# A fill on GpSimd behind each gather, and half of the last-layer matrices moved between the expert blocks

### What is the reference?

```python
h = gelu(x @ Wi[id] + bi[id]);  x = layernorm(h @ Wo[id] + bo[id] + x) * gamma[id] + beta[id]     # layer 0
h = norm_over_tokens(layernorm(x)) * film_gamma(id) + film_beta(id)                               # layer 1
gates, idx = top_k(softmax(h @ router_w), 2);  gates /= gates.sum()
y = sum over 2 chosen experts: gate * (relu(h @ exp_w1[e] + exp_b1[e]) @ exp_w2[e] + exp_b2[e]);  x = x + y
x = rotate pairs of features by (theta, phi)                                                      # layer 2
hidden = gelu(x @ down_W.T + down_b) @ expert_W[id].T + expert_b[id] + domain_emb[id]             # layer 3
x = layernorm(hidden @ up_W.T + up_b + x) * ln_gamma + ln_beta
```

### What does the change do?

A fill of a 1 x 512 tile with a wait for it is put on GpSimd behind each gather from the third on, and behind each of the sixteen row fetches of the first half. Eight of the sixteen last-layer products, and their copies on ScalarE, move to blocks 19 and 20. The logits of odd groups go to another PSUM bank, so their matmuls wait for less, and the fourth bias add on GpSimd goes behind two powers.

```diff
+        rest = sb("rest", [1, 512])
+        logits = lambda g, k: (logit_bank, inv_bank)[g % 2][:, k * E1:(k + 1) * E1]
-        m3_bank = (bank[0], bank[1], bank[2], bank[7])
+        m3_bank = (bank[0], bank[7], bank[0], bank[7])
...
# GpSimd, end of gather(n)
+                if n >= 2:
+                    pause()
+
+            def pause():
+                ch.do(g_.memset(rest[:], 0.0))
+                ch.settle()
...
-            add_bo(3)
             power(1, 1)
             power(2, 0)
+            add_bo(3)
             power(2, 1)
...
                 if i < len(first_half):
                     fetch_row(*first_half[i])
+                    pause()
                 if BL + LEAD + i < NBLK:
                     gather(BL + LEAD + i)
...
# ScalarE: two copies before the blocks, evac_m3(2) at k == 19 and evac_m3(3) at k == 20
-            for i in range(4):
+            def evac_m3(i):
                 act.wait_ge(p_m3, i + 1)
                 a_.activation(m3[0:A, GS * i:GS * (i + 1), :], m3_bank[i][0:A, :], ACT.Copy).then_inc(a_m3, 1)
+            evac_m3(0)
+            evac_m3(1)
...
# TensorE, route(g)
-                if g >= 1:
-                    pe.wait_ge(a_hrow, g)
-                    pe.wait_ge(v_top, g)
-                else:
+                if g >= 2:
+                    pe.wait_ge(v_top, g - 1)
+                if g == 0:
                     pe.wait_ge(v_pro, 5)
...
+                if g >= 1:
+                    pe.wait_ge(a_hrow, g)
...
# TensorE: experts3(0), experts3(1) before the blocks, experts3(2) at k == 19, experts3(3) at k == 20
+                for e in range(GS * i, GS * (i + 1)):
+                    last = mm(m3_bank[i][0:A, (e % GS) * D:(e % GS + 1) * D], w3[:, e, :], uwT)
+                last.then_inc(p_m3, 1)
...
             pe.wait_ge(v_exp, 1)
-            pe.wait_ge(a_m3, 5)
+            pe.wait_ge(a_gelu, NB)
```

More of the change, by code:

```diff
@@ L721, in _ @@
                     a_.activation(warm[:], ones_row[:], ACT.Gelu).then_inc(ac, 1)
+                if k == 19:
+                    evac_m3(2)
+                if k == 20:
+                    evac_m3(3)
                 if k == 37:
@@ L824, in route @@
                     pe.wait_ge(a_hT, GS * g + k + 1)
-                    last = mm(logit_bank[:, k * E1:(k + 1) * E1], hT[:, g % 2, k * P:(k + 1) * P], rw)
+                    last = mm(logits(g, k), hT[:, g % 2, k * P:(k + 1) * P], rw)
                 last.then_inc(p_logit, 1)
+                if g >= 1:
+                    pe.wait_ge(a_hrow, g)
                 for k in range(GS):
@@ L878, in _, with experts3 @@
             inverse(0)
-            pe.wait_ge(l_w3, 16)
-            for e in range(E3):
-                if e == 0:
+            def experts3(i):
+                if i == 0:
+                    pe.wait_ge(l_w3, 16)
                     pe.wait_ge(a_hT, 2 * GS)
-                if e == GS:
-                    pe.wait_ge(a_gelu, NB)
-                if e == 3 * GS:
+                if i == 1:
                     pe.wait_ge(a_hrow, 2)
-                last = mm(m3_bank[e // GS][0:A, (e % GS) * D:(e % GS + 1) * D], w3[:, e, :], uwT)
-                if e % GS == GS - 1:
-                    last.then_inc(p_m3, 1)
+                if i == 2:
+                    pe.wait_ge(a_hT, NG * GS)
+                if i == 3:
+                    pe.wait_ge(a_hrow, NG)
+                for e in range(GS * i, GS * (i + 1)):
+                    last = mm(m3_bank[i][0:A, (e % GS) * D:(e % GS + 1) * D], w3[:, e, :], uwT)
+                last.then_inc(p_m3, 1)
+            experts3(0)
+            experts3(1)
             pe.wait_ge(l_w2, 16 * (E1 + 1))
@@ L983, in _ @@
                     inverse(1)
+                if k == 19:
+                    experts3(2)
+                if k == 20:
+                    experts3(3)
                 if k == 37:
+                    pe.wait_ge(a_m3, 5)
                     pe.wait_ge(l_m3, 16)
@@ L1166, in top2 @@
                 for k in range(GS):
-                    do(v_.max(top_v[:, GS * g + k, :], logit_bank[:, k * E1:(k + 1) * E1]))
+                    do(v_.max(top_v[:, GS * g + k, :], logits(g, k)))
                 for k in range(GS):
                     ch.wait_for(before + k + 1)
-                    do(v_.max_index(top_i[:, k, :], top_v[:, GS * g + k, :], logit_bank[:, k * E1:(k + 1) * E1]))
+                    do(v_.max_index(top_i[:, k, :], top_v[:, GS * g + k, :], logits(g, k)))
                 settle()
```

### Where does the old version spend its time?

How to read it: one execution, slowest core, us unless ns; L and a number is a source line. 1 busy time by engine, 2 the same in 40 slices (tenths; PEclk the granted TensorE clock), 3 DMA queues, 4 the chain that set the end, 5 groups by cost and what they waited for, 6 DMA issues and landing times.

```text
span 292.9 us, 5741 instructions
## 1 busy us (share of the span) xinstructions
PE 203.5 (69%) x1374; PEld 181.5 (62%) x1374; DVE 105.7 (36%) x507; ACT 115.7 (39%) x367; POOL 101.7 (35%) x118
## 2 busy tenths in 40 slices
PE   7999798789984768796459450059999983083560
PEld 6999798568874667695359450059998962051330
DVE  4328977991640023740224100021140344323151
ACT  2345966434572316564036201026663553020121
POOL 3114151188187100307700777630000402743610
PEclk9999999857996559979659955558999998555555
DMA  7989967994453334354314431324453211301200
GB/s 215 320 231 272 277 175 229 281 285 128 147 168 87 76 87 126 117 123 135 97 63 135 128 99 54 51 81 136 143 153 109 82 29 45 86 23 54 56 18 18
DMA packets 40475, 37.60 MB, mean 128 GB/s; under 512 B 4482, under 2 KB 31004, under 8 KB 40444
## 3 DMA queue, kind: packets, MB, share of 16 engines
q1 hardware_dynamic: 33419, 29.32, 33.7%
q0 software_dynamic: 2496, 5.12, 7.5%
q10 hardware_dynamic: 4528, 2.81, 3.4%
HBM read 32.11 MB, written 5.11 MB: 127 GB/s over the span
## 4 chain that ended last, share of the span: by engine, by line
PE 48%; issue 15%; another core or an unknown queue 14%; DVE 7%; POOL 6%; ACT 4%; DMA 3%; ACTq 1%; POOLq 0%; DVEq 0%
PE bank L745 44%; POOL w_place L483 4%; DMA w_place<-slot_rows,slot_i 3%; PE bank L896 2%; ACT hid L668 2%; POOL rs L496 1%; DVE hot_in L1231 1%; PE bank L756 1%; DVE st L1330 1%; POOL rstd L457 1%; PE bank L828 1%; ACT gotT L658 1%; ACT h_row L584 1%; DVE xbT L1322 1%
## 5 line engine op out<-in xcount | busy, mean ns | idle before, releaser
L745 PE MATMUL bank<-w,hid 128*128 x368 | 57.9, 308 | 44.7 <-ACT gotT L658 28.9
L745 PEld LDWEIGHTS bank<-w,hid 128*128 128x128 f32 x368 | 52.0, 218 | 47.4 <-issue 47.2
L668 ACT ACTIVATE hid<-bank,small 128x128 f32<-128x128 f32 x184 | 52.6, 370 | 62.2 <-PE bank L745 43.2
L745 PE MATMUL bank<-gotT,w_now 128*128 128x128 f32 x368 | 58.0, 308 | 2.8 <-ACT gotT L658 1.0
L745 PEld LDWEIGHTS bank<-gotT,w_now 128*128 128x128 f32 x368 | 52.0, 218 | 7.8 <-issue 5.8
L1305 DVE TENSOR_TENSOR y_blk<-bank,b_tab 128x128 f32<-128x128 f32 x46 | 13.4, 291 | 119.2 <-PE bank L745 59.1
L472 POOL DMA_INDIRECT got<-h_rows,src_i x46 | 44.7, 972 | 27.9 <-issue 11.8
L483 POOL DMA_INDIRECT w_place<-slot_rows,slot_i x32 | 31.1, 971 | 23.8 <-DMA slot_rows<-y_blk 14.7
L658 ACT ACTIVATE gotT<-bank 128x128 f32<-128x128 f32 x46 | 13.0, 285 | 36.2 <-remote 27.1
L496 POOL TENSOR_TENSOR rs<-ve,minus_half 128x2 f32<-128x2 f32 (+1 forms) x6 | 4.9, 820 | 61.6 <-DVE ve L1335 61.6
L610 ACT ACTIVATE act<-bank,small 128x128 f32<-128x128 f32 x64 | 18.3, 373 | 17.7 <-PE bank L745 17.7
(11 more groups left out here) (189 smaller groups left out, 257.7 us busy)
## 6 DMA issues: line engine op xcount, KB each, us to landing
w_now<-in_exp_w SPq DMA_DIRECT2D x46, 256.0 KB
w_place<-in_l_wi SPq DMA_DIRECT2D x16, 256.0 KB, 4.3
w_place<-in_l_wo SPq DMA_DIRECT2D x16, 256.0 KB, 4.7
slot_rows<-y_blk SPq DMA_DIRECT2D x46, 64.0 KB
rows<-in_l_rows SPq DMA_DIRECT2D x16, 128.0 KB, 3.3
w<-in_exp_w SPq DMA_DIRECT2D x8, 256.0 KB
x_sb<-in_x ACTq DMA_DIRECT2D x4, 256.0 KB, 4.5
h_rows<-h_row ACTq DMA_DIRECT2D x4, 256.0 KB, 4.0
```

The source lines that it names most:

```text
L668: last = a_.activation(hid[:, n % 2, c, :], up_bank(n)[:, c * P:(c + 1) * P], ACT.Relu, bias=cols[:, bass.ds(e * FC + (R_B1 + c), 1)])
L745: return t_.matmul(out_, lhsT, rhs, start=start, stop=stop)
```

### What were the times without the change?

| | before |
|---|---|
| median of 3 runs | 295.42 us (294.54 to 295.87) |
| profiled execution | 294.64 us, span 292.9 us, mean granted TensorE clock 0.782 |
| TensorE matmul busy | 203.5 us (69%) |
| VectorE / ScalarE / GpSimd busy | 105.7 / 115.7 / 101.7 us |
| gathers (L472) | 46, mean 972 ns |
| row fetches (L483) | 32, mean 971 ns |
| DMA, mean | 128 GB/s |

### Faster or slower?

Run time went down by 16.0%.

The changed kernel takes 248.85 us (median of 10 runs, 245.81 to 251.06), the kernel before 294.43 us beside it (10 runs, 293.16 to 297.16). The ratio is 0.840, with a 95% interval of 0.835 to 0.844. The profiled execution spans 248.4 us at a mean granted clock of 0.846, against 292.9 us at 0.782.

A forecast was written before the change was run, and what follows sets the result against it. The prediction took the run of 46 expert blocks, held up by a backlog of closely spaced gathers, to bound the kernel. It summed 295.4 - 45 + 7 - 1 to about 256 us, 8 times in 10 between 243 and 279 us.

The forecast's parts named there:

- The main cause: Across the 46 expert blocks: gathers or row fetches issued by GpSimd every 1.26 us build a backlog holding up all engines.
- The feared outcome: On GpSimd: holes last as long as it issues, whatever the spacing; strings stretched 40% make 40 us 56, about 311 us.
- the later estimate: Not in the prediction; forecasts for one-column and 256-column fills supposed the backlog drains at one gather in about 1.4 us.
- up to 45 us of holes: Among the expert blocks: waits removed by the fills, 40.1 us booked to an unknown releaser plus 5.20 us to issue.
- The 7 us given back: Second half: gathers every 3.6 us against 2.1 us blocks use up the eleven-block lead before the last gathers, costing 7 us.
- The rest of the change: Matrices moved from before the first block save about 3 us, 2 us return; second logit bank, later bias add under 1.
- The matrices: Sixteen products in 7.29 us before the first block; half gone saves about 3 us, 2 us return between blocks.

### Why was the prediction right, and where its terms were off?

The forecast was 256 us, with 243 to 279 us as its range, and 248.85 us were measured.

**The main cause was named rightly.** What shortened the kernel is the time that the fills put between GpSimd's indirect DMAs: it alone brought 41.9 of the 45.6 us. The forecast held that indirect DMAs issued by GpSimd every 1.26 us build a backlog that holds up all engines, and that a fill of about 0.5 us would let it drain. The fills alone, added to the kernel before, brought it from 294.22 us (measured beside it) to 252.35 us, and the waits that the profile could put down to no instruction and no DMA it knows were gone; everything else in the change, without the fills, brought it only to 287.13 us. A fill of one column, with the same wait behind it, left 292.02 us, so time between the issues is what was missing. A fill twice as long behind every second issue gave 246.81 us, as good as the change: the mean rate counts, not the single gap. That fits a backlog; the backlog itself was not seen, and where it stands is open (below).

**The feared outcome did not come.** The forecast's way to 311 us was that the idle stretches last as long as GpSimd issues, at whatever spacing. At 1.75 us from issue to issue no wait among the blocks is ended by an unknown releaser any more.

**The drain rate was not in the forecast, and the later estimate of it was too quick.** The later estimate was one issue per some 1.4 us. With the fill cut from 512 to 256 columns, at a spacing of 1.53 us, the kernel took 262.61 us and many short holes stayed. By the runs the rate that is free of holes in this kernel lies between one issue per 1.53 us and one per 1.72 us.

**The term "up to 45 us of holes" left the clock out.** Between the first gather and the first power of the last layer (GpSimd's inverse square root there) TensorE lost 33.3 us of idle time (50.5 to 17.3 us), net of the new wait, and besides that 12.1 us of busy time (119.8 to 107.7 us), since behind the holes it had worked at the lower level (eight matmuls in 2.07 us at a granted clock of 0.50, against 1.13 us at 1.00 ahead of them); with the holes gone the granted clock rose from 0.76 to 1.00 in the stretch from the second half's first gather to the first row fetch. About 1.3 us of the 12.1 are by estimate the moved matrices: of their products 57.72 + 7.03 - 58.89 = 5.9 us fell into these stretches before, and 56.48 + 3.62 - 57.66 = 2.4 us and two groups of 1.06 us after. So holes and give-back came to -33.3 us of idle time where the forecast had 7 - 45 = -38 us, and the busy time, for which it had next to nothing, gave 12.1 us. With the new wait of 6.1 us added back the holes were some 39 us, not 45. So the sum came out near partly by luck: holes taken too large stood in for a clock left out.

**The 7 us given back were of about the right size by luck, for the wrong reason.** The forecast had the last gathers come too late for their blocks. Between 113 and 180 us TensorE waited 0.5 us for a gather's data. What came late was the eighth row fetch of the first half, issued at 161.70 us: VectorE stood 9.43 us for it, behind block 35, with the bias adds of the blocks behind it, and TensorE stood 6.09 us.

**The rest of the change was at most slightly undersized.** The forecast gave the matrices, the logit bank and the later bias add 1 to 2 us net. The matrices came out as it said: their products ahead of the blocks went from 7.03 to 3.62 us (3.4 us saved, 3 forecast), and the eight that moved cost two groups of 1.06 us between the blocks (2 forecast). All of it together is worth 3.5 us with the fills, not surely more than noise. Without the fills the kernel is 7.1 us faster for it (ratio 0.972, 0.964 to 0.981), but there the unexplained waits of ScalarE also fell from 43.7 to 29.9 us, so this is no price of the rest of the change alone.

**What stays open** is through which path the backlog holds the engines. With the loads of the expert number into registers left out, the kernel before took 277.48 us (one run, 294.22 us with them) and still had ScalarE wait up to 10.9 us for an unknown releaser, so these loads are not the whole cause, at most a part. Loading of instructions is not the cause of the two stretches that ended at 139.59 and 148.15 us: the queues that carry instructions moved no packet from 129 to 153 us. And close spacing alone did no harm at the end of the changed kernel, where no blocks run: eight row fetches follow each other from 203.48 us on at one per 1.30 us, no wait is ended by an unknown releaser, and the last of them released VectorE as soon as one with a fill ahead of it (2.53 us at 185.65 us):

```profile
212.60 2.46 DMA w_place<-slot_rows,slot_i
```

Among the blocks of the kernel before, TensorE stopped about 4 us into a string of such issues (the string began at 83.14 us, the stop at 87.04 us). So something that the blocks do seems to be needed beside it, which was not tested; whether it is semaphore updates, their reads or something else that stands in the queue, no run tells.

### What carries over to other kernels?

Where several engines stand still together, and the profile names no releaser it knows, look at what GpSimd issues at that time: here indirect DMAs of 128 rows at one per 1.26 us stopped TensorE, ScalarE and VectorE, TensorE for 19.9 us at the longest, and 0.5 us of nothing behind each gave 42 us back. Set the pause by the mean rate, and no longer than the holes need, since the next consumer pays for it; the rate that was enough here, between 1.53 and 1.72 us per issue, is known for this kernel's blocks only. Before pacing a queue, look for the in-order engine that waits for its last item, and put that wait later in its program; that last step was not tried here.

### What did the runs show of the hardware?

ScalarE's idle times before instructions with an unknown releaser have no fixed length. In the kernel before they were 3.85, 4.51, 4.51, 8.28, 8.30 and 14.20 us, most of them near 4 us or twice that, and without register loads four of eleven were 3.98, 3.99, 4.50 and 4.54 us. But the other seven there range from 0.35 to 10.92 us, and with fills of one column 6.97, 7.67, 9.73 and 11.42 us occur, so that one passage through a queue takes some 4 us is a guess that the runs do not show.

The instruction that issues a gather or fetch is over long before its data are there: the row fetch at 185.65 us took GpSimd 0.95 us, and 2.53 us passed until it released VectorE. The Trainium skill says so of DMAs issued by GpSimd (Perfetto Trace Analysis, section "DMA Instruction — SWDGE (GPSIMD)"): the profile's end of such an instruction is the end of writing descriptors, not of moving data. The trace agrees.

DMA bandwidth was not the limit in the longest idle stretch before: from 172 to 192 us the hardware queues moved no packet, and the gathers and fetches that filled the time took about a fifth of the DMA engines' time.
